# Scaling P by the reciprocal of its row sum on GpSimd instead of VectorE

### What is the reference?

```python
xn = _layernorm(x, axis=-1)                       # x: (4, 2048, 4096) float32
x = x + attn(xn, Wq, Wkv, Wo) + ffn(xn, w_q, scales)

# attn: nh = 32 heads of hd = 128, one key and one value head
q = (xn @ Wq).reshape(B, S, nh, hd)
kv = xn @ Wkv
k, v = (kv[..., :hd], kv[..., hd:])
scores = jnp.einsum('bqhd,bkd->bhqk', q, k) * scale
scores = jnp.where(causal[None, None], scores + bias[None], -jnp.inf)
probs = jax.nn.softmax(scores, axis=-1)
attn = jnp.einsum('bhqk,bkd->bqhd', probs, v)
out = attn.reshape(B, S, H) @ Wo

# ffn: w_q (4096, 4096) int32 in blocks of 32
W = ((w_q - 128.0).reshape(O, I // 32, 32) * scales[:, :, None]).reshape(O, I)
return jnp.einsum('bsi,oi->bso', xn, W)
```

### What was edited?

The scaling of P moves from VectorE's program to GpSimd's. GpSimd's loads of Wq, which stood in one loop, and the first loads of the next stage now stand between its items. The order of what is left on VectorE is the same.

```diff
--- before.py
+++ after.py
@@ in gpsimd_program
-            for h in range(2, NH):
-                if h >= NH1 + 2 or q_tile(h - 2) + 1 >= NT:
-                    wq_load(h)
-            e.wait_ge(q_ok, q_done(NH - 2))
-            e.dma_start(out=wit[0][:], in_=wqi_d[0]).then_inc(wi_ld[0], 16)
-            e.wait_ge(q_ok, q_done(NH - 1))
-            e.dma_start(out=wot[0][:], in_=wo_d[0]).then_inc(wo_ld[0], 16)
-            e.wait_ge(mx_ok, NCH)
-            e.dma_start(out=wit[1][:], in_=wqi_d[1]).then_inc(wi_ld[1], 16)
+            def normalise(g):
+                n = 256 * (ITEMS[g][1] + 1)
+                e.wait_ge(rc_ok, g + 1)
+                e.tensor_scalar(p_slice(g, n), p_slice(g, n), rc[:, g % 4:g % 4 + 1], None,
+                                ALU.mult).then_inc(pn_ok, 1)
+
+            for g in range(NI):
+                for h in range(NH1 + 1, NH):
+                    if g == max(0, (h - 1 - NH1) * PAIR - NORM):
+                        wq_load(h)
+                if g == (NH - 1 - NH1) * PAIR - NORM:
+                    e.wait_ge(q_ok, q_done(NH - 2))
+                    e.dma_start(out=wit[0][:], in_=wqi_d[0]).then_inc(wi_ld[0], 16)
+                if g == QSTEPS - NORM:
+                    e.wait_ge(q_ok, q_done(NH - 1))
+                    e.dma_start(out=wot[0][:], in_=wo_d[0]).then_inc(wo_ld[0], 16)
+                if g == NI - 1:
+                    e.wait_ge(mx_ok, NCH)
+                    e.dma_start(out=wit[1][:], in_=wqi_d[1]).then_inc(wi_ld[1], 16)
+                normalise(g)
@@ in vector_program
-            def normalise(g):
-                n = 256 * (ITEMS[g][1] + 1)
-                e.wait_ge(rc_ok, g + 1)
-                e.tensor_scalar(p_slice(g, n), p_slice(g, n), rc[:, g % 4:g % 4 + 1], None,
-                                ALU.mult).then_inc(pn_ok, 1)
-
...
-                if NORM <= g < NI + NORM:
-                    normalise(g - NORM)
```

### What did one profiled run look like?

One profiled execution on the slowest core, in us unless ns is written; L12 is line 12 of the kernel. 1 busy time (PEld: TensorE's weight loads), 2 busy tenths in 40 slices (PEclk: granted clock), 3 DMA queues, 4 the chain that ended last, 5 costly groups with the idle time before them and its releaser, 6 DMA issues.

```text
span 1898.8 us, 29411 instructions; the slowest of 8 cores (1892.2 to 1898.8 us)
## 1 busy us (share of the span) xinstructions
PE 1815.4 (96%) x10896; PEld 950.2 (50%) x10896; DVE 871.3 (46%) x1737; ACT 681.4 (36%) x988; POOL 112.4 (6%) x118
## 2 busy tenths in 40 slices
PE   2889999999999999999989999999999999999999
PEld 2666555555555555555544444444444444444444
DVE  4655377777777777777784221222122122122210
ACT  1343477777777777777773000000000000000000
POOL 2333000000000000000000000000000000000000
PEclk9899999999999999999989999999999999999999
DMA  9875322122122122122216765565566556655620
GB/s 261 247 229 136 65 46 36 33 46 45 23 46 45 24 46 46 23 46 46 38 31 119 153 129 102 110 136 114 103 124 133 102 107 134 116 103 121 135 67 22
DMA packets 30522, 174.94 MB, mean 92 GB/s; under 512 B 3504, under 2 KB 7600, under 8 KB 15792
## 3 DMA queue, kind: packets, MB, share of 16 engines
q0 software_dynamic: 14112, 102.80, 32.9%
q1 hardware_dynamic: 16272, 70.26, 10.8%
HBM read 259.06 MB, written 16.78 MB: 145 GB/s over the span
## 4 chain that ended last, share of the span: by engine, by line
PE 90%; issue 3%; DVE 3%; DMA 2%; ACT 1%; POOL 1%; DVEq 0%; SPq 0%; ACTq 0%; POOLq 0%
PE psE L722 23%; PE psE L688 23%; PE psQ L570 20%; PE psV L683 7%; PE psT L665 6%; PE psS L651 6%; PE psKV L609 3%; DMA xblk<-x 2%; PE psV L570 2%; PE psT L586 1%; DVE lnst L367 1%; DVE qat L410 1%; ACT pt L546 1%; POOL xn_tm L325 1%; DVE sb L427 1%
## 5 line engine op out<-in xcount | busy, mean ns | idle before, releaser
L570 PE MATMUL psQ<-xnt,wqs 128*128 128x512 bf16 x1888 | 447.8, 379 | 12.1 <-DVE qat L410 12.1
L688 PE MATMUL psE<-xnt,wit 128*128 128x512 bf16 x2048 | 450.5, 380 | 1.0 <-DVE wit L453 1.0
L722 PE MATMUL psE<-qat,wot 128*128 128x512 bf16 x2048 | 447.1, 379 | 0.0
L546 ACT COPY pt<-psT 128x1024 bf16<-128x1024 bf16 (+5 forms) x384 | 292.7, 797 | 141.9 <-PE psT L665 141.8
L535 ACT ACTIVATE pb<-sb,mx 128x2048 bf16<-128x2048 f32 (+7 forms) x256 | 322.2, 1259 | 49.4 <-DVE mx L427 48.2
L722 PEld LDWEIGHTS psE<-qat,wot 128*128 128x128 bf16 x2048 | 200.1, 98 | 241.9
L427 DVE CUSTOM_DVE_ANT_0 sb<-psS,rel_s 128x1024 f32<-128x1024 f32 (+3 forms) x256 | 261.4, 1021 | 130.1 <-PE psS L651 112.6
L688 PEld LDWEIGHTS psE<-xnt,wit 128*128 128x128 bf16 x2048 | 200.3, 98 | 239.7 <-issue 2.0
L480 DVE SCALAR_TENSOR_TENSOR wit<-wit,sct 128x4096 bf16<-128x4096 bf16 x31 | 137.2, 4424 | 338.8 <-DMA wit<-wqi 338.8
L570 PEld LDWEIGHTS psQ<-xnt,wqs 128*128 128x128 bf16 x1888 | 173.8, 98 | 180.7 <-issue 15.4
L489 DVE TENSOR_TENSOR xo<-psE,xo 128x512 f32<-128x512 f32 x64 | 41.2, 685 | 355.4 <-PE psE L688 355.4
(11 more groups left out here) (44 smaller groups left out, 589.4 us busy)
## 6 DMA issues: line engine op xcount, KB each, us to landing
xblk<-x SPq DMA_DIRECT2D x16, 2048.0 KB, 13.5
wqs<-wq POOLq DMA_DIRECT2D x32, 1024.0 KB, 9.9
wit<-wqi POOLq DMA_DIRECT2D x32, 1024.0 KB, 11.7
wot<-wo POOLq DMA_DIRECT2D x32, 1024.0 KB, 19.1
xo<-xT SPq DMA_DIRECT2D x32, 512.0 KB, 18.8
out<-xo SPq DMA_DIRECT2D x32, 512.0 KB, 14.8
wkvb<-wkv POOLq DMA_DIRECT2D x1, 2048.0 KB, 25.4
sct<-scales SPq DMA_DIRECT2D x32, 64.0 KB, 16.8
```

The costliest lines, as they stand in the source:

```text
L546: e.copy(bass.AP(pt, c0, [[18 * 512, 128], [512, b - a], [1, 128]]), psT[:, i % 2 * 1024:i % 2 * 1024 + (b - a) * 128].rearrange("p (i c) ...
L570: ins = e.matmul(q_bank(i)[:], wqs[:, w0:w0 + 128], xnt[:, dt * 1024 + qc * 512:dt * 1024 + (qc + 1) * 512], start=(dt == 0), stop=(dt == 31))
L688: return e.matmul(e_bank(ob, half), wit[ob % 3][:, dt * 128:(dt + 1) * 128], xnt[:, dt * 1024 + half * 512:dt * 1024 + (half + 1) * 512], ...
L722: ins = e.matmul(e_bank(ob, half), wot[ob % 4][:, h * 128:(h + 1) * 128], qat[:, h * 1024 + half * 512:h * 1024 + (half + 1) * 512], start ...
```

### How long did it take before?

| | before |
|---|---|
| time, median of 3 runs | 1901.57 us (1900.94 to 1902.2) |
| the profiled execution's own time | 1900.36 us |
| its span on the slowest core | 1898.8 us |
| TensorE (PE) busy | 1815.4 us, 96% |
| VectorE (DVE) busy | 871.3 us, 46% |
| ScalarE (ACT) busy | 681.4 us, 36% |
| GpSimd (POOL) busy | 112.4 us, 6% |
| from 400 to 600 us: PE, DVE, ACT, POOL busy | 193.85, 146.88, 152.02, 3.70 us |

### What happened to the run time?

Run time went up by 2.6%.

The kernel became slower: 1951.53 us (median of 4 runs, 1951.27 to 1952.53) against 1901.57 us (median of 3 runs); the ratio on record is 1.0258, interval 1.0225 to 1.0291. Of the two medians the difference is 50.0 us. A fourth run of the kernel before took 2011.54 us: some runs of any kernel here fall in a slower state, with a lower granted clock on some cores, and they are left out of every comparison.

A forecast was written before the change was run, and what follows sets the result against it. TensorE was taken to bound the kernel; 1901.6 us less about 1.5 us from relieving VectorE, with nothing new waited for, gave 1900 us, 8 times in 10 between 1895 and 1904 us.

The forecast's parts named there:

- the price of a scaling: GpSimd's scaling of P: estimated 0.92 ns an element, 1.2 us for 1280 elements, 1.9 us for the longest item.
- The safety margin: GpSimd's scaling of one item ahead of TensorE's transposes: even at twice the estimated cost it would be in time.
- The loads of Wq: GpSimd's loads placed between its scalings: they keep many microseconds of room, so nothing new is waited for.
- The gain from relieving VectorE: TensorE's 9.7 us of rests behind ScalarE's copies of transposed P: a tenth to a third saved, some 1 to 3 us.
- TensorE's rests behind VectorE's eviction of Q: Rests of 11.1 us while heads are worked through: claimed to be the turnaround of one PSUM bank and to stay.
- those behind ScalarE's copies: TensorE's 9.7 us of rests, put down to late exponentials after late row minima: some 1 to 3 us to be saved.
- The strongest way to the other side: GpSimd's traffic on P slows VectorE's row minima (375 us) by 10%, ending near 1912 us; slower overall given 0.14.

### Why was the prediction wrong?

**The main cause.** GpSimd's `tensor_scalar` with one operation and `None` for the second took 2.52 ns an element, so the 256 scalings made 811.8 us of work. With its loads between them GpSimd needed 843 us for a stage that had lasted 788, and TensorE waited for it: 44.3 us of its idle time ahead of the transposes of P ended with a scaling, and the kernel took 1951.5 us instead of 1901.6. With the same instruction carrying a second operation (add 0.0) and nothing else changed, the scalings took 314.1 us and the kernel 1899.1 us, 0.9984 of before (0.9974 to 0.9994).

**The step that failed: the price of a scaling.** The prediction priced the moved work at 0.92 ns an element and concluded that nothing new is waited for. I said, "I estimate 0.92 ns an element, 1.2 us for the 1280 elements of one item and 1.9 us for the longest." Measured were 3.5 and 5.4 us. The estimate came from the normalisation on the same engine, 3754 ns for 4096 elements. That instruction multiplies and adds; the moved one only multiplies. I took the lesser work to be no dearer and looked at the number of elements alone. With four forms of the scaling in one kernel, the one that multiplies and then adds 0.0 took 1968 ns for 2048 elements and the one that only multiplies 5435. A float32 input (5433) or an input from elsewhere (5435) changed nothing. The estimate of 1.9 us was right for an instruction that the change doesn't hold. Why one operation takes longer than two stays open.

**The safety margin was taken on the wrong quantity.** I said, "Even at twice that cost it would be in time", which is a statement on one item's lateness. It was about three times the cost (3181 ns a scaling on average against the 1.1 us estimated), and what broke was throughput: 811.8 us of scalings and some 16 us of load issues do not fit in 788 us. That it is throughput was shown by scaling only three quarters of each P, the rest left unscaled: 628.6 us of work, 1904.8 us for the kernel, so that nearly a quarter less work took away 47 of the 50 us. Twice my cost would have been 2 times 1.1 us an item, some 560 us, which lies below that: the sentence would probably have held, and it was the factor that was too small.

What has to fit is the work of each head, not only the sum over the stage. With every fourth head in the fast form GpSimd had 687.7 us of scalings, 100 us less than the stage, and the kernel took 1937.8 us, 36 us more than before; with every second head in a fast form it had 562.9 us, and the kernel took 1920.9 us, 19 us more. A slow head's 25.4 us of scalings exceed the 24.6 us that a head had lasted. The reading, not tested by itself: GpSimd gets an item two steps behind the scores and owes it to TensorE two steps later, so it can't work ahead in a quick head.

The Trainium skill, "GPSIMD Engine Reference", section 4.1 "Engine selection", says that on GpSimd an operation with one input goes roughly at line rate. The trace fits that for two operations (0.83 ns an element, from 474 ns for 256 and 1968 ns for 2048) and not for one (2.52 ns). Section 3.1 of the same page of the Trainium skill, "Elementwise — side-by-side cycle accounting", gives 1.03 cycles an element for a body of up to two operations, so by that page the single one should be no slower; here the measurement decides.

**The loads of Wq.** I said that they "keep many microseconds of room". That was right: with the scaling back on VectorE and only the loads' places changed the kernel took 1902.4 us, 1.0002 of before (0.9993 to 1.0012).

**The gain from relieving VectorE.** I gave 1 to 3 us. It is real: with the fast form of the scaling the kernel was 2.9 us faster, with an interval of about 1 to 5 us. But it came through the other wait. I had said that TensorE's rests behind VectorE's eviction of Q would stay, and looked for the gain in those behind ScalarE's copies. Over the eight cores the rests behind the eviction were 12.1 to 12.8 us before and 9.1 to 9.7 us with the fast form; they were 12.1 to 12.8 us too when only the places of the loads were changed, with the scaling still on VectorE. Those behind ScalarE's copies were 10.9 to 12.0 us before and 12.1 to 12.5 us with the fast form: no gain. VectorE now stood ready for an eviction more often (idle until the Q product for 37.2 us instead of 14.1). So the size was right by luck, and the place wrong.

```profile
L570 PE MATMUL psQ<-xnt,wqs 128*128 128x512 bf16 x1888 | 447.8, 379 | 12.1 <-DVE qat L410 12.1
L573 PE MATMUL psQ<-xnt,wqs 128*128 128x512 bf16 x1888 | 447.8, 379 | 9.1 <-DVE qat L421 9.1
```

The first line is of before, the second of the run with the fast form.

**The strongest way to the other side.** I named a slowing of VectorE's row minima and 1912 us. It didn't happen: one of 1024 elements took 1222 ns before and 1223 ns after. What did slow down were the four parts of the dequantisation, which have two operands in SBUF, from 4.9 to 10.7 us together; TensorE's wait behind them grew by 2.4 us, from 1.0 to 3.4. With the fast form they took 6.4 us and the wait was 1.5. With three quarters of each scaling in the slow form it was 2.9 us. By these waits it is worth a few microseconds of the 50 at most.

**Where the 50.9 us of the span stand.** TensorE's idle time ahead of the transposes of P grew by 40.5 us (11.4 to 51.9), behind the dequantisation by 2.4 and ahead of the scores by 2; behind the eviction of Q it shrank by 3.2. That leaves about 9 us, and TensorE's busy time in the profile is 9.6 us longer (1815.4 to 1825.0) with the same number of matmuls; the ends of matmuls are modelled in it, and I didn't find out more.

### What carries over to other kernels?

Before work is moved to another engine, take its price from an instruction with the same list of operations on that engine, not only the same engine and size; where none is in the trace, measure the form first. Then compare two sums: the receiving engine's work with the time there is for it, and only after that the lateness of one item. Do it for each stretch that the buffers let it catch up in, here about a head, and not only for the whole stage: with 562.9 us of scalings in a stage of 788 this kernel still lost 19 us, because every second head was overfull. And when a `tensor_scalar` on GpSimd has one operation, try it with a neutral second one: here it made the instruction 2.8 times as fast at 2048 elements (5435 to 1968 ns).

### What did the runs show of the hardware that was not expected?

- On GpSimd, `tensor_scalar` over 128 x 2048: one operation 5368 to 5443 ns (multiply by a row's value, multiply by a constant, add), two operations 1965 to 2039 ns. The multiplication by a row's value took the same from a bf16 and a float32 input (5435 and 5433 ns) and in place or not (5435 ns both).
- VectorE does the one-operation scaling of 2048 bf16 elements in 749 ns, a seventh of GpSimd's 5433 ns.
- An instruction of VectorE with two operands in SBUF took up to 4.14 us instead of 1.2 beside GpSimd's long scalings, while the row minima, with one operand in PSUM and one in SBUF, kept their time. The Trainium skill, "SBUF — State Buffer", section "SBUF: two separate sides", describes a port pair shared by these two engines that one of them holds for the whole instruction, also against a VectorE instruction with two inputs in SBUF. The trace agrees that it waits, and that it isn't slowed when it starts first: the dequantisation that began at 1025.10 us, ahead of a scaling that began at 1025.34, took 1.20 us. It doesn't show that the pair is held for the whole of a scaling with one operation: the dequantisation that began at 1016.18 took 1.33 us and ended at 1017.51, inside the scaling of 2048 elements that ran from 1012.73 to 1018.17, and the one that began at 1020.08 ended at 1024.22, ahead of the end of the scalings beside it at 1024.44. Beside the fast form it does fit: there the dequantisation that began at 983.29 took 2.31 us and ended 1.07 us after the scaling that ran from 982.98 to 984.53.

```profile
1012.73 5.44 POOL L342 TENSOR_SCALAR pb<-pb,rc 128x2048 bf16<-128x2048 bf16 x1
1018.74 5.70 POOL L342 TENSOR_SCALAR pb<-pb,rc 128x256 bf16<-128x256 bf16 x2
...
1016.18 1.33 DVE L458 SCALAR_TENSOR_TENSOR wit<-wit,sct 128x1024 bf16<-128x1024 bf16 x1
```
